# A Perceiver kernel: the prologue of the first cross attention in another order

## The edit

TensorE, VectorE: turning the first context block comes ahead of the query projection. On VectorE the bias rows are prepared before the weights, and both before the query's chain; on TensorE the seven value tiles of the first half of the heads come ahead of the query's 16 turns. The turn of the normalised x is written to a bank of `ps_s` in place of the ring. Three buffers (`bk16`, `qx`, `O`) are cleared by GpSimd ahead of its first mask conversion, and no longer by VectorE. SyncE waits for the first mask's conversion before it loads the second mask. The diff, cut to its core:

```diff
@@ -558,9 +558,11 @@
             def masked_block(b, m, kind):
 
                 if kind != "final":
-                    if kind != "first":
+                    if kind == "first":
+                        sp.wait_ge(mask_ready, 1)
+                    else:
                         sp.wait_ge(L0.negmax, b * HEADS)
-                        sp.sem_inc(sp_asked, 1)
+                    sp.sem_inc(sp_asked, 1)
                     mask_load(b + 1, (m + 1) % 3)
                 for h in (0, 1, 2, 4):
                     transpose_probs(L0, b, h, kind)
@@ -702,6 +704,9 @@
                 pool.tensor_scalar(masks[m].bitcast(FP32), masks[m], 0.0, -MASKED, ALU.is_equal,
                                    ALU.mult).then_inc(mask_ready, 1)
 
+            pool.memset(bk16[:, :], 0.0)
+            pool.memset(qx[:, 0:2048], 0.0)
+            pool.memset(O[:, :], 0.0).then_inc(stage("x0.cleared"), 1)
             after(pool, "headmask")
             mask_convert(0, 0)
 
@@ -1068,9 +1073,6 @@
                     natural(L, L.slot(L.start, 0), 0, t, L.at_first(g), L.before.index(g) + 1)
 
             def cross(L):
-                context(L, [(g, L.at_first(g), i + 1) for i, g in enumerate(L.context_groups())])
-                if not L.crossbar:
-                    first_values(L, range(TILES))
                 for t in range(L.ahead):
                     g = ("natural", 1, t)
                     natural(L, L.slot(L.start, 1), 1, t, L.at_first(g), L.before.index(g) + 1)
@@ -1201,25 +1203,24 @@
 
             arrived(dve, "x")
             layernorm("x0", X[:, :], xn[:, :])
-            take("x0.xT", xT[:, :, :], ps_ring[:, 0:D].rearrange("p (c n) -> p c n", c=DC))
+            take("x0.xT", xT[:, :, :], ps_s[:, 1024:1024 + D].rearrange("p (c n) -> p c n", c=DC))
+            context(L0, [(g, L0.at_first(g), i + 1) for i, g in enumerate(L0.context_groups())])
             arrived(dve, "x0")
-            after(dve, "x0.q")
-            split_weights([(w[:, :, q * P:(q + 1) * P], q * D + v * P, P)
-                           for q in range(2) for v, w in enumerate((wk0, wv0))]).then_inc(stage("x0.w16"), 1)
-
-            after(dve, "ident")
-            link(dve.memset(bk16[:, :], 0.0))
+            after(dve, "x0.cleared")
             link(dve.tensor_scalar(bk16[0:2, :], bkf[:, 0:D], WSCALE, None, ALU.mult))
             link(dve.scalar_tensor_tensor(out=bkf[:, D:2 * D], in0=bkf[:, 0:D], scalar=WSCALE, in1=bk16[0:2, :],
                                           op0=ALU.mult, op1=ALU.subtract))
+            after(dve, "ident")
             link(dve.tensor_scalar(bkf[:, 2 * D:3 * D], bk16[0:2, :], ident[0:2, 0:1], None, ALU.mult))
             dve.scalar_tensor_tensor(out=bk16[0:2, :], in0=bkf[:, D:2 * D], scalar=ident[0:2, 1:2],
                                      in1=bkf[:, 2 * D:3 * D], op0=ALU.mult, op1=ALU.add).then_inc(stage("x0.bk"), 1)
+            split_weights([(w[:, :, q * P:(q + 1) * P], q * D + v * P, P)
+                           for q in range(2) for v, w in enumerate((wk0, wv0))]).then_inc(stage("x0.w16"), 1)
+            after(dve, "x0.q")
             link(dve.tensor_tensor(qn[:, 0:D], ps_o[:, 0:D], rows[:, BQ0, :], ALU.add))
             link(dve.tensor_scalar(qn[:, 0:D], qn[:, 0:D], -0.25, None, ALU.mult))
             link(dve.tensor_copy(qhi[:, 0:D], qn[:, 0:D]))
             link(dve.tensor_tensor(qlo[:, 0:D], qn[:, 0:D], qhi[:, 0:D], ALU.subtract))
-            link(dve.memset(qx[:, 0:2048], 0.0))
 
             view = qx[:, 0:2048].rearrange("p (pair s copy s2 part d) -> p pair s copy s2 part d",
                                            pair=8, s=2, copy=2, s2=2, part=2)
@@ -1228,8 +1229,8 @@
                 for s_ in range(2):
                     for part in range(2):
                         ins = dve.tensor_copy(view[:, :, s_, i, s_, part, :], q4[:, :, s_, :])
-            link(ins)
-            dve.memset(O[:, :], 0.0).then_inc(stage("x0.qx"), 1)
+            ins.then_inc(stage("x0.qx"), 1)
+            first_values(L0, range(TILES))
             after(dve, "x0.qxT")
             dve.tensor_copy(q16[:, :, 0, :], ps_s16[:, 0:2048].rearrange("p (h q) -> p h q", h=HEADS))\
                .then_inc(stage("x0.q16"), 1)
@@ -1626,13 +1627,6 @@
                     project_keys(L, 0, t, L.at_first(("natural", 0, t)))
 
             def cross(L):
-                if not L.kept:
-                    pe.wait_ge(L.ctx_in, 16)
-                for g in L.context_groups():
-                    context(L, g, L.at_first(g))
-                out_of_ring(L, [L.at_first(c) for c in L.last_in_banks(L.context_groups())])
-                if not L.crossbar:
-                    first_values(L, range(TILES))
                 for t in range(L.ahead):
                     project_keys(L, 1, t, L.at_first(("natural", 1, t)))
                 for x in ([] if L.crossbar else (0, 1)):
@@ -1723,19 +1717,25 @@
                 return ins
 
             after(pe, "ident")
-            turn_norm("x0.xT", "x0.xn", xn)
+            after(pe, "x0.xn")
+            turn(xn, ps_s[:, 1024:1024 + D], DC).then_inc(stage("x0.xT"), 1)
+            pe.wait_ge(L0.ctx_in, 16)
+            for g in L0.context_groups():
+                context(L0, g, L0.at_first(g))
             arrived(pe, "x0")
             after(pe, "x0.xT.sb")
             project(ps_o[:, 0:D], lambda c: xT[:, c, :], lambda c: wq0[:, c, :]).then_inc(stage("x0.q"), 1)
+            out_of_ring(L0, [L0.at_first(c) for c in L0.last_in_banks(L0.context_groups())])
+            after(pe, "ones16")
+            after(pe, "x0.bk")
+            after(pe, "x0.w16")
+            first_values(L0, range(TILES))
             after(pe, "x0.qx")
             after(pe, "ident16")
             for h in range(HEADS):
                 ins = pe.transpose(ps_s16[:, h * P:(h + 1) * P], qx[:, h * P:(h + 1) * P], ident16[:, :])
             ins.then_inc(stage("x0.qxT"), 1)
             after(pe, "x0.q16")
-            after(pe, "x0.w16")
-            after(pe, "x0.bk")
-            after(pe, "ones16")
             cross(L0)
             after(pe, "x0.rden")
             per_row(range(4), ps_s).then_inc(stage("x0.rden_rows"), 1)
```

## The program it belongs to

```python
q = _split_heads(query @ Wq + bq)        # query: layernorm of x, 128 x 256
k = _split_heads(key @ Wk + bk)          # key = value = ctx_1024, 12544 x 256
v = _split_heads(value @ Wv + bv)
scores = jnp.einsum('bhqd,bhkd->bhqk', q, k) / np.sqrt(D_K)
scores = jnp.where(mask == 0, -1000000000000.0, scores)
weights = jax.nn.softmax(scores, axis=-1)
out = jnp.einsum('bhqk,bhkd->bhqd', weights, v)
```

## Where the time went without the edit

| what | value |
|---|---|
| time, median of 3 runs | 1648.2 us |
| the profiled execution's own time | 1647.24 us |
| span of the profiled execution | 1644.9 us |
| TensorE matmul busy | 1432.6 us (87%) |
| VectorE / ScalarE / GpSimd busy | 1171.8 / 1055.0 / 790.9 us |
| mean granted TensorE clock | 0.968 of full speed |

### Profiler output for the unedited kernel

One profiled execution on the slowest core, in us unless ns is written; L12 is line 12 of the kernel. 1 busy time (PEld: TensorE's weight loads), 2 busy tenths in 40 slices (PEclk: granted clock), 3 DMA queues, 4 the chain that ended last, 5 costly groups with the idle time before them and its releaser, 6 DMA issues.

```text
span 1644.9 us, 43393 instructions
## 1 busy us (share of the span) xinstructions
PE 1432.6 (87%) x17233; PEld 959.6 (58%) x17233; DVE 1171.8 (71%) x2624; ACT 1055.0 (64%) x2152; POOL 790.9 (48%) x749
## 2 busy tenths in 40 slices
PE   4788888888888866898999999999999999984899
PEld 3566666666666644784555555555555555553788
DVE  4788887888888975536777777777777777775443
ACT  1788787888877872446666666666666666661365
POOL 2777787777877870002444544444444444550000
PEclk9999999999999997899999999999999999997899
DMA  6688888898889776555899998899979989873496
GB/s 208 136 169 174 166 176 165 171 171 172 173 166 168 152 125 227 204 156 100 171 153 171 160 163 155 154 175 156 164 152 158 170 163 157 150 121 105 166 338 216
DMA packets 736508, 275.35 MB, mean 167 GB/s; under 512 B 667994, under 2 KB 725812, under 8 KB 736052
## 3 DMA queue, kind: packets, MB, share of 16 engines
q1 hardware_dynamic: 736308, 272.59, 80.4%
HBM read 92.57 MB, written 12.98 MB: 64 GB/s over the span
## 4 chain that ended last, share of the span: by engine, by line
PE 52%; DVE 13%; ACT 11%; issue 10%; DMA 7%; POOL 6%; SPq 0%; DVEq 0%; POOLq 0%; ACTq 0%
PE ps_ring L1488 12%; PE ps_o L1565 10%; DMA probsT<-expert_w 5%; PE ps_o L1699 5%; PE ps_s L1528 5%; DVE probsT L991 3%; PE ps_s L1536 3%; POOL expert_w L737 3%; PE ps_s L1671 3%; DVE vals L991 2%; ACT vals L800 2%; ACT probs L827 2%; PE ps_ring L1439 2%; ACT kT L827 2%; PE ps_o L1488 2%
## 5 line engine op out<-in xcount | busy, mean ns | idle before, releaser
L1488 PE MATMUL ps_ring<-w,ctxT 128*128 128x512 f16 (+1 forms) x1842 | 361.2, 333 | 18.9 <-DVE kT L1005 15.0
L1018 DVE CUSTOM_DVE_ANT_0 masked_s<-ps_s,pad,neg 128x896 f32<-128x896 f32 x224 | 256.8, 1147 | 77.4 <-issue 55.0
L1488 PEld LDWEIGHTS ps_ring<-w,ctxT 128*128 128x128 f16 x1842 | 160.4, 98 | 171.0 <-DVE kT L1005 26.4
L735 POOL CAST expert_w<-probs 128x896 f16<-128x896 f32 x112 | 104.4, 932 | 278.1 <-ACT probs L827 278.1
L827 ACT ACTIVATE probs<-masked_s,neg 128x896 f32<-128x896 f32 x224 | 234.0, 1045 | 3.3 <-DVE neg L1018 2.9
L800 ACT ACTIVATE vals<-ps_ring 128x256 f16<-128x256 f32 (+1 forms) x248 | 117.6, 474 | 162.9 <-PE ps_ring L1488 136.6
L737 POOL TENSOR_TENSOR expert_w<-probs,expert_w 128x896 f16<-128x896 f32 x112 | 212.0, 1892 | 9.0
L1565 PE MATMUL ps_o<-probsT,vals 128*32 128x128 f16 (+1 forms) x6160 | 155.6, 224 | 39.7 <-DMA probsT<-expert_w 33.4
L991 DVE SCALAR_TENSOR_TENSOR vals<-ps_ring,vals 128x256 f16<-128x256 f32 (+1 forms) x248 | 133.3, 537 | 79.7 <-ACT vals L800 78.8
L1565 PEld LDWEIGHTS ps_o<-probsT,vals 128*32 128x32 f16 (+1 forms) x6160 | 134.7, 105 | 82.6 <-issue 77.4
L991 DVE SCALAR_TENSOR_TENSOR probsT<-ps_ring,probsT 128x384 f16<-128x384 f32 (+1 forms) x224 | 135.8, 617 | 8.5 <-ACT probsT L800 7.8
(11 more groups left out here) (359 smaller groups left out, 2839.9 us busy)
## 6 DMA issues: line engine op xcount, KB each, us to landing
expert_w<-in_L_ffn_W_dram SPq DMA_DIRECT2D x32, 1024.0 KB, 6.1
third<-in_ctx_dram SPq DMA_DIRECT2D x14, 896.0 KB, 7.0
kept_ctxT<-ctxT SPq DMA_DIRECT2D x14, 896.0 KB, 8.6
expert_w<-in_L_ffn_W_in_dram SPq DMA_DIRECT2D x8, 1024.0 KB, 6.6
expert_w<-in_L_ffn_W_out_dram SPq DMA_DIRECT2D x8, 1024.0 KB, 5.9
ctxT<-kept_ctxT SPq DMA_DIRECT2D x14, 512.0 KB, 5.1
ctxT<-kept_ctxT SPq DMA_DIRECT2D x14, 384.0 KB, 4.2
probsT<-expert_w SPq DMA_TRANSPOSE x168, 4.3
```

The source lines that it names most:

```text
L735: pool.tensor_copy(hi, whole(L, h)).then_inc(L.lead, 1)
L1018: dve.tensor_tensor_reduce(masked_s[:, n, :], ps_s[:, 1024 * n:1024 * n + BLK], added, 1.0 if L.masked else -1.0, neg[:, (m + 2) % 3, h:h ...
L1488: ins = pe.matmul(dst, ctxT[:, x, c, t * P:(t + 1) * P], w16[:, c, y, half * w:(half + 1) * w], start=i == 0, stop=i == len(passes) - 1 an ...
```

## A guess before measuring

A serial prologue, with TensorE waiting for VectorE, was taken as the bound. Starting the second-half values 11 to 12.5 us earlier, less at most 2 us for earlier loads and stores, gave 1636.8 us, range 1633.0 to 1642.0.

## Timing with the edit

The edit hardly moved the run time (-0.49%).

The changed kernel took 1641.15 us (median of 5 runs, 1638.86 to 1644.16), the kernel before 1648.20 us beside it (5 runs, 1647.28 to 1653.77). The ratio is 0.9951, with a 95% interval of 0.9930 to 0.9971: 7 us faster by the medians. The span of the profiled execution went from 1644.9 to 1639.1 us, matmul busy time from 1432.6 to 1439.7 us, and the mean granted clock from 0.968 to 0.958.

What follows compares the result with a forecast made beforehand.

Steps and rivals of the forecast that it cites:

- The context's turns would start at about 7.2: Prologue, TensorE: the first context block, turned at 25.49 before, would be turned from about 7.2 us.
- the value tiles at 17.2: Prologue: VectorE, free at about 12.8, prepares bias and weights, so the first value tile starts at about 17.2 us.
- the seven tiles end at about 25: Prologue, TensorE: seven value tiles take 8.1 us, hiding VectorE's query chain of some 3 us, until about 25.
- the next tile start at 26.7 to 28.3: Prologue's end: query turns and q16 copy add at most 3.2 us; second-half values start 11 to 12.5 us earlier.
- The earlier loads and stores might cost up to 2 us: Second block's context, its store and mask come earlier, against the tail of the weight loads; at most 2 us taken off.
- The heads depend on each other and not on absolute time, so the shift should last to the end: Heads behind the prologue: the 11 to 12.5 us gained at the first second-half value tile should remain at the end.
- The way to a slower end: Second block's turns wait for loads queued behind weights; bigger traffic delays probability transposes; about 1651 us, chance of slower 0.03.

Runs made afterwards that it cites:

- the second sitting: Later session of follow-up runs: the changed kernel, unedited, against new runs of the kernel before; 1635.41 us beside 1654.49, ratio 0.9902.

## Afterwards

### Why the prediction was right in direction and in the prologue, and wrong in one step

What was measured: 1641.15 us beside 1648.20 for the kernel before, 7 us faster, inside the forecast range of 1633 to 1642 but near its upper end; the forecast value was 1636.8, or 11.4 us faster. The ratio, 0.9951 (0.9930 to 0.9971), is a gain of 0.49%, just short of the gain of over 0.5% that had been given a chance of 0.84. That the time lies in the range is in part luck: single executions of the changed kernel took from 1631.96 to 1644.16 us, which is wider than the range.

The main cause is the order of the prologue. TensorE had stood idle 9.56 us ahead of the query's turns while VectorE prepared weights, bias and query, and the context, landed long before, was turned only at 25.49. In the changed kernel it is turned at 7.32, and the first value tile of the second half of the heads, the first work behind the prologue, starts at 27.23 in place of 39.23. With the new order alone, the buffers still cleared by VectorE, that tile starts at 29.68 and the kernel takes 1644.86 us beside 1655.42 for the kernel before; with the clears moved alone it starts at 37.95 and the kernel takes 1653.03.

Step by step:

- *The context's turns would start at about 7.2, the value tiles at 17.2, the seven tiles end at about 25, the next tile start at 26.7 to 28.3.* Measured: 7.32, 17.04, about 25, 27.23. Nearly every duration had been taken from a row of the kernel before, and the work was the same in the new place. Only the lower end, 26.7, was too early: behind tiles that end at 25 and a copy of 1.3 it left the query's turns some 0.4 us, and they took 1.06.
- *The earlier loads and stores might cost up to 2 us.* They cost nothing at the first turn of the second context block, which starts at 34.01 where it had started at 46.00: 12.0 earlier, as the tiles ahead of it.
- *The heads depend on each other and not on absolute time, so the shift should last to the end.* This step failed: it put the clock inside the blocks at nothing. GpSimd converts one mask in each of the 14 blocks; the conversion that had run at 102.65 came 10.87 us earlier, the one that had run at 468.77 only 5.50. In each of the first twelve blocks TensorE waits 1.3 to 3.1 us for a transposed tile of probabilities. Behind that wait the clock can be granted at half, and over the ten waits from 140 to 530 us it was so eight times in the changed kernel's profile and four times in the kernel before. About 1.1 us goes with each. With 32 throwaway products in that wait the clock read 1.00 from 60 to 540 us in both kernels, the distance between them was 12.54 us at the second mask conversion and 12.40 at the last, and the two kernels took 1637.43 and 1648.78 us: 11.35 apart, the forecast size.
- *The way to a slower end (loads behind each other, 1651 us).* Nothing of it was seen.

Of the clock itself, the Trainium skill says in "TensorE: Matmul & The Clock Gate", section "HAM oscillation — how this bites in real kernels", that a wait for DMA which recurs in a loop can throttle the array again in every pass. The trace agrees in kind: eight of ten passes were slowed. The same page, section "What's actually happening", says the gate's observation runs free of the kernel's start. That would make the number of falls vary between executions of one kernel; the granted clock of the changed kernel did vary, from 0.957 to 0.971 over eleven executions, of the ten waits eight were followed by a fall in one profiled execution and six in another, and its advantage over the kernel before was 7 us in one sitting and 19 in another. In the second sitting its clock was not the lower one (medians 0.964 and 0.961), and beside the result the kernel before had run in the faster half of its spread (1647.28 to 1653.77 us; 1646.23 to 1663.61 in the 40 later executions). So the loss of 5 us inside the blocks belongs to the two profiled executions and is no fixed price of the change. Whether the new place of the blocks also matters stays open, and so does what makes up the rest of the 19 us.

### What to carry to other kernels

In a serial prologue, list what each piece of work really waits for: work whose input has landed goes ahead of work that waits for another engine, and its gain can be read off the rows before it is built. A microsecond gained at the start is not yet a microsecond at the end: where the loop behind it has a short TensorE wait in every pass, look at the granted clock after that wait in both kernels, and fill the wait (here worth 0.45% to the kernel before by itself) before judging a change of half a per cent.

### What the runs showed of the hardware

Equal waits give unequal clocks. A TensorE wait of 2.70 us was followed by half clock in one kernel and by full clock in the other, and in the changed kernel waits of 1.95 and 2.05 us were followed by a fall while one of 3.00 was not. The same wait of the same kernel also went both ways: 2.73 us with a fall behind it in one execution, 2.66 us without one in another.

GpSimd's clears held up VectorE. VectorE's and GpSimd's timelines of the changed kernel, in order of time:

```profile
3.88 1.81 POOL L708 MEMSET probsT<- 128x2048 f16 x1
...
4.32 2.40 DVE L981 TENSOR_SCALAR xn<-X,meanvar,sd 128x256 f32<-128x256 f32 x1
5.62 0.95 POOL L709 MEMSET O<- 128x1024 f32 x1
```

The normalised x took 2.40 us and ended at 6.72, just behind the second of two clears that ran back to back until 6.57. With the clears on VectorE it took 0.41; with the clears on GpSimd in the old order it took 2.49. The Trainium skill, in "SBUF — State Buffer", section "SBUF: two separate sides", says that GpSimd and some VectorE operations share a pair of ports that one of them holds for a whole instruction while the other is blocked; the trace agrees in kind, and here VectorE did not get in between the two clears either. It cost little: the context, which the next work needs, started to be turned at 7.32 with the clears on GpSimd and at 6.99 with them on VectorE.
